# A gated delta-rule layer: streams of a chunk told apart, GpSimd operations joined, and tokens ordered by step and block

## The edit

Four things change together. Before, three stores of q, k, v and one of beta count on one semaphore, and k, v and beta are loaded behind all four; after, each stream has its own semaphores, v and beta are stored and loaded first, and a load waits for its own store alone. The projections read the transposed input with a step of four tokens, so that within a chunk the columns stand by (step, block) and not by (block, step); GpSimd's and VectorE's reads of one step over the blocks then lie side by side, and ScalarE's staging puts the natural order back, with two instructions where one was in two of its three copies. On GpSimd three products of queries and keys become two, and two pairs of small products in each output group become one instruction each. VectorE finishes k ahead of q. Some semaphores of the set-up are merged.

```diff
+            def k_in(c):
+                sp.wait_ge(k_stored, 16 * (c + 1))
+                if c:
+                    sp.wait_ge(staged, 6 * c)
+                    sp.wait_ge(qk_products, 2 * c)
...
+            def v_in(c):
+                sp.wait_ge(v_stored, 16 * (c + 1))
+                if c:
+                    sp.wait_ge(pre, PRE_OPS * (c - 1) + BS + 1)
...
             for i in range(NCH - 1):
-                if ahead:
-                    pairs_in(i + 1)
+                k_in(i + 1)
...
                 if prep:
-                    pairs_out(i + 2)
+                    v_out(i + 2)
+                    beta_out(i + 2)
+                    v_in(i + 2)
+                    beta_in(i + 2)
+                    k_out(i + 2)
+                    q_out(i + 2)
...
-            by_step = wv[:].rearrange("p f (n j) -> p f j n", j=BS)
-            k_step = pin[:, 0].rearrange("p d (n j) -> p d j n", j=BS)
-            q_step = q_p[:].rearrange("p d (n j) -> p d j n", j=BS)
+            by_step = wv[:].rearrange("p f (j n) -> p f j n", j=BS)
+            k_step = pin[:, 0].rearrange("p d (j n) -> p d j n", j=BS)
+            q_step = q_p[:].rearrange("p d (j n) -> p d j n", j=BS)
...
-                pool.wait_ge(kv_loaded, 16 * 3 * (c + 1))
+                pool.wait_ge(k_loaded, 16 * (c + 1))
+                pool.wait_ge(beta_loaded, 16 * (c + 1))
...
-                tt(qk[:, :, 0], q_step[:, :, 0], k_step[:, :, 0], ALU.mult).then_inc(qk_products, 1)
-                tt(qk[:, :, 1:3], bc(q_step[:, :, 1], 2, 2), k_step[:, :, 2:4], ALU.mult).then_inc(qk_products, 1)
-                tt(qk[:, :, 3], q_step[:, :, 2], k_step[:, :, 3], ALU.mult).then_inc(qk_products, 1)
+                tt(qk[:, :, 0:2], q_step[:, :, 0:2], k_step[:, :, 0::2], ALU.mult).then_inc(qk_products, 1)
+                tt(qk[:, :, 2:4], q_step[:, :, 1:3], bc(k_step[:, :, 3], 2, 2), ALU.mult).then_inc(qk_products, 1)
...
-                for i in range(2):
-                    tt(later[:, i], u[:, n, :, 2 + i], bc(qdot[:, 1 + i, n], 2, HD), ALU.mult).then_inc(o_part, 1)
+                tt(later, u[:, n, :, 2:4].rearrange("p n m i -> p i n m"), bc(qdot[:, 1:3, n], 3, HD), ALU.mult).then_inc(o_part, 1)
...
-                for j, k in ((0, 0), (2, 3)):
-                    tt(oq[:, :, j, :, HD], u[:, n, :, k], bc(qdot[:, k, n], 2, HD), ALU.mult).then_inc(o_part, 1)
+                tt(oq[:, :, 0::2, :, HD].rearrange("p n j m -> p j n m"), u[:, n, :, 0::3].rearrange("p n m j -> p j n m"),
+                   bc(qdot[:, 0::3, n], 3, HD), ALU.mult).then_inc(o_part, 1)
...
-                nc.scalar.activation(nw[late].rearrange("p n a d j -> p (n a) d j"),
-                                     wv[:, 0:HD, t].rearrange("p d (x j) -> p x d j", j=2), ACT.Copy, scale=-1.0).then_inc(staged, 1)
+                steps = wv[:].rearrange("p f (a j n) -> p a n f j", a=BS // 2, j=2)
+                for a in range(BS // 2):
+                    last = nc.scalar.activation(nw[late][:, :, a], steps[:, a, n, 0:HD], ACT.Copy, scale=-1.0)
+                last.then_inc(staged, 1)
...
-                    last = nc.tensor.matmul(out_bank, wt[:, k], x[:, :, times], start=(p == 0), stop=(p == len(passes) - 1))
+                    last = nc.tensor.matmul(out_bank, wt[:, k], x[:, :, times].rearrange("p b (n j) -> p b j n", j=BS),
+                                            start=(p == 0), stop=(p == len(passes) - 1))
...
                 dve.wait_ge(norm_ready, c + 1)
+                tt(qkv[:, 1], qkv[:, 1], bank[:, KB, :], ALU.mult).then_inc(qk_ready, 1)
                 stt(qkv[:, 0], qkv[:, 0], QSCALE, bank[:, QB, :], ALU.mult, ALU.mult).then_inc(qk_ready, 1)
-                tt(qkv[:, 1], qkv[:, 1], bank[:, KB, :], ALU.mult).then_inc(qk_ready, 1)
```

More of the change, by code:

```diff
@@ L301, in build @@
                 for g in range(len(GROUPS))]
-        go, w_loaded, taps_ready = sem("go"), sem("w_loaded"), sem("taps_ready")
+        go, w_loaded = sem("go"), sem("w_loaded")
         pool_ready = sem("pool_ready")
@@ L323, in build @@
         norm_log, norm_ready, qk_ready = sem("norm_log"), sem("norm_ready"), sem("qk_ready")
-        qkv_stored, kv_loaded, q_loaded = sem("qkv_stored"), sem("kv_loaded"), sem("q_loaded")
+        q_stored, k_stored, v_stored, beta_stored = sem("q_stored"), sem("k_stored"), sem("v_stored"), sem("beta_stored")
+        q_loaded, k_loaded, v_loaded, beta_loaded = sem("q_loaded"), sem("k_loaded"), sem("v_loaded"), sem("beta_loaded")
         pre, kdot_ready, q_turned = sem("pre"), sem("kdot_ready"), sem("q_turned")
@@ L377, in build @@
         PRE_OPS = 2 + (BS - 1) + 2 * (BS - 1)
-        GROUP_OPS = BS + 6
+        GROUP_OPS = BS + 4
         NG = len(O_GROUPS)
@@ L440, in first_in @@
[L440 to L451, removed]
@@ L453, in pairs_out @@
-            def pairs_out(c):
-                one, two, three = held(sp, c + 1), held(sp, 2 * (c + 1)), held(sp, 3 * (c + 1))
-                sp.wait_ge(go, 1)
[L457 to L483, removed]
+            def store_qkv(c, z, stored):
+                sp.dma_start(s_qkv[c, z].rearrange("b p t -> p b t"),
+                             qkv[:, z, :].rearrange("p (b t) -> p b t", b=B)).then_inc(stored, 16)
+            def q_out(c):
+                sp.wait_ge(qk_ready, 2 * (c + 1))
+                store_qkv(c, 0, q_stored)
@@ new lines, in k_out, with v_out, beta_out @@
+            def k_out(c):
+                sp.wait_ge(qk_ready, 2 * c + 1)
+                store_qkv(c, 1, k_stored)
+            def v_out(c, first=False):
+                sp.wait_ge(silu_ready, 3 * c + (2 if first else 3))
+                store_qkv(c, 2, v_stored)
+            def beta_out(c):
+                sp.wait_ge(beta_ready, c + 1)
+                sp.dma_start(s_beta[c].rearrange("b h t -> h b t"),
+                             beta_T[:].rearrange("h (b t) -> h b t", b=B)).then_inc(beta_stored, 16)
@@ new lines, in k_in @@
+            def k_in(c):
[3 more added lines that the diff above has]
+                    sp.wait_ge(qk_products, 2 * c)
+                sp.dma_start(pin[:, 0].rearrange("p d t -> p (d t)"),
+                             s_qkv[c, 1].rearrange("b (h d) t -> (b h) (d t)", h=H)).then_inc(k_loaded, 16)
+            def v_in(c):
+                sp.wait_ge(v_stored, 16 * (c + 1))
+                if c:
+                    sp.wait_ge(pre, PRE_OPS * (c - 1) + BS + 1)
+                sp.dma_start(pin[:, 1].rearrange("p d t -> p (d t)"),
+                             s_qkv[c, 2].rearrange("b (h d) t -> (b h) (d t)", h=H)).then_inc(v_loaded, 16)
@@ L484, in q_in, with beta_in @@
+            def beta_in(c):
+                sp.wait_ge(beta_stored, 16 * (c + 1))
+                if c:
+                    sp.wait_ge(pre, PRE_OPS * (c - 1) + BS + 1)
+                sp.dma_start(beta_p[:], s_beta[c].rearrange("b h t -> (b h) t")).then_inc(beta_loaded, 16)
+            def q_in(c):
+                last, matched = held(sp, c), held(sp, 2 * c)
+                sp.wait_ge(go, 1)
+                sp.wait_ge(q_stored, 16 * (c + 1))
                 if due(last):
@@ L548, in _ @@
             sp.dma_start(wtap[:, 0:KC], d["conv"][:, 0:KC]).then_inc(taps_loaded[2], 16)
[L549 removed]
+            sp.dma_start(x_b[:].rearrange("p j d -> p (j d)"), d["x"][1]).then_inc(xb_loaded, 16)
             sp.dma_start(ident[:], d["ident"]).then_inc(prep_loaded, 16)
@@ L556, in _ @@
                 sp.dma_start(dst, src).then_inc(w_loaded, 16)
-            first_out()
+            v_out(0, first=True)
+            beta_out(0)
             first_x(2)
-            first_in()
-            first_q_out()
-            q_in(0)
-            pairs_out(1)
+            v_in(0)
+            beta_in(0)
+            k_out(0)
+            k_in(0)
+            q_out(0)
+            q_in(0)
+            v_out(1, first=True)
+            beta_out(1)
+            k_out(1)
+            q_out(1)
+            v_in(1)
+            beta_in(1)
             load_x(3)
             for i in range(NCH - 1):
-                ahead, prep, far, o = i + 1 < NCH, i + 2 < NCH, i + 4 < NCH, i - 1
-                if ahead:
-                    pairs_in(i + 1)
+                prep, far, o = i + 2 < NCH, i + 4 < NCH, i - 1
+                k_in(i + 1)
                 if i >= 3:
@@ L574, in _ @@
                     load_xr(o)
-                if ahead:
-                    q_in(i + 1)
+                q_in(i + 1)
                 if prep:
-                    pairs_out(i + 2)
+                    v_out(i + 2)
[4 more added lines that the diff above has]
+                    q_out(i + 2)
                 if far:
@@ L588, in _ @@
             heads_load(NCH - 1)
-            sp.wait_ge(qkv_stored, 16 * 4 * NCH)
+            sp.wait_ge(v_stored, 16 * NCH)
             sp.dma_start(qkv[:, 2], d["x"][NCH - 1]).then_inc(xr_loaded, 16)
@@ L807, in _ @@
             pool.wait_ge(pool_ready, POOL_ALL)
-            nc.gpsimd.memset(every[:], 1.0).then_inc(consts, 1)
```

(87 more changed lines are left out.)

20 lines of the change are left out of this document (3 added, 17 removed).

## What the kernel has to compute

```python
# q, k, v: 16 heads of 8; each is silu(short_conv(x @ W.T)) over 4 taps; q and k are l2-normed
def step(S, inp):
    q_t, k_t, v_t, b_t = inp
    v_new = (v_t - jnp.einsum('bhd,bhdm->bhm', k_t, S)) * b_t[..., None]
    S = S + jnp.einsum('bhd,bhm->bhdm', k_t, v_new)
    o_t = jnp.einsum('bhd,bhdm->bhm', q_t, S)
    return (S, o_t)
...
x = x + _L0_attn_a_ref(_layernorm(x), ...)
x = x + _L0_ffn_ref(_layernorm(x), ...)
x = x + _L0_attn_b_ref(_layernorm(x), ...)
x = x + _L0_ffn_ref(_layernorm(x), ...)
```

## Where the time went without the edit

| what | value |
|---|---|
| time, median of three | 920.2 us (919.88 to 926.3) |
| the profiled execution | 915.26 us, span 913.5 us |
| busy over the span: PE, DVE, ACT, POOL | 669.0, 597.1, 481.5, 478.1 us |
| the chain that ended last | PE 35%, ACT 15%, another core or an unknown queue 11%, issue 10%, DVE 10%, POOL 9%, DMA 7% |
| DVE busy in the page's 40 slices, tenths | 4679889999999999886654735482644714160324 |
| POOL busy in the same slices | 2049997989898989577043033306132243315060 |
| granted TensorE clock in the same slices | 9866679999999989999887877797888958695997 |

### Its profile

One profiled execution on the slowest core, in us unless ns is written; L12 is line 12 of the kernel. 1 busy time (PEld: TensorE's weight loads), 2 busy tenths in 40 slices (PEclk: granted clock), 3 DMA queues, 4 the chain that ended last, 5 costly groups with the idle time before them and its releaser, 6 DMA issues.

```text
span 913.5 us, 17645 instructions
## 1 busy us (share of the span) xinstructions
PE 669.0 (73%) x5488; PEld 530.5 (58%) x5488; DVE 597.1 (65%) x1698; ACT 481.5 (53%) x1270; POOL 478.1 (52%) x550
## 2 busy tenths in 40 slices
PE   5654558989898976777767886794877977681775
PEld 3432337767677765565555645583666756571755
DVE  4679889999999999886654735482644714160324
ACT  4974487979796956475452613452341613340422
POOL 2049997989898989577043033306132243315060
PEclk9866679999999989999887877797888958695997
DMA  5320404040403030102323333234242424242511
GB/s 189 84 72 12 107 13 107 13 118 14 118 11 107 11 106 13 58 1 90 108 71 90 93 103 92 80 97 116 66 130 85 138 59 132 75 131 79 162 49 41
DMA packets 106768, 74.02 MB, mean 81 GB/s; under 512 B 44992, under 2 KB 94656, under 8 KB 106432
## 3 DMA queue, kind: packets, MB, share of 16 engines
q1 hardware_dynamic: 102080, 63.58, 24.4%
q0 software_dynamic: 4608, 9.45, 3.5%
HBM read 45.47 MB, written 27.53 MB: 80 GB/s over the span
## 4 chain that ended last, share of the span: by engine, by line
PE 35%; ACT 15%; another core or an unknown queue 11%; issue 10%; DVE 10%; POOL 9%; DMA 7%; SPq 3%; DVEq 0%; POOLq 0%; ACTq 0%
PE bank L2134 5%; PE bank L2113 5%; PE bank L2006 4%; PE bank L2037 4%; POOL oq_mem L887 3%; PE bank L1748 2%; ACT prod_mem L1310 2%; ACT hid L1178 2%; DMA s_beta<-beta_T 2%; POOL kk L838 2%; DMA beta_p<-s_beta 2%; PE bank L1868 2%; PE bank L1840 1%; PE bank L2104 1%
## 5 line engine op out<-in xcount | busy, mean ns | idle before, releaser
L1840 PE MATMUL bank<-w,hid 128*128 128x128 f32 x768 | 98.3, 283 | 25.7 <-DVE y_even L2726 13.0
L1840 PEld LDWEIGHTS bank<-w,hid 128*128 128x128 f32 x768 | 93.6, 197 | 35.6 <-issue 12.8
L2134 PE MATMUL bank<-w,wv 128*128 x448 | 70.9, 308 | 45.2 <-ACT wv L1350 20.3
L887 POOL TENSOR_TENSOR oq_mem<-hist_mem,q_t 128x384 f32<-128x384 f32 (+1 forms) x96 | 101.6, 1100 | 0.0
L2986 DVE TENSOR_TENSOR hist_mem<-bank,causal 128x1024 f32<-128x1024 f32 x32 | 39.1, 1222 | 83.7 <-PE bank L2006 33.8
L2134 PEld LDWEIGHTS bank<-w,wv 128*128 128x128 f32 x448 | 62.4, 215 | 53.9 <-issue 53.4
L1178 ACT ACTIVATE hid<-bank 128x512 f32<-128x512 f32 x112 | 62.3, 593 | 48.5 <-PE bank L1820 29.9
L970 POOL DMA_INDIRECT qkv<-s_ys,back_at x32 | 30.4, 949 | 89.6 <-issue 48.3
L955 POOL DMA_INDIRECT s_xs<-xf,row_at x40 | 38.7, 966 | 72.5 <-DVE row_at L3053 43.0
L1343 ACT COPY sig<-bank 128x256 f32<-128x256 f32 x56 | 20.8, 374 | 94.9 <-remote 55.0
L945 POOL TENSOR_TENSOR x_in<-x_b,bo_rows 128x512 f32<-128x512 f32 x8 | 10.2, 1272 | 112.2 <-DVE oq_mem L3019 26.4
(11 more groups left out here) (303 smaller groups left out, 1878.4 us busy)
## 6 DMA issues: line engine op xcount, KB each, us to landing
hid<-in_w SPq DMA_DIRECT2D x72, 128.0 KB
s_qkv<-qkv SPq DMA_DIRECT2D x24, 256.0 KB, 3.4
pin<-s_xs SPq DMA_DIRECT2D x76, 64.0 KB
pin<-s_qkv SPq DMA_DIRECT2D x16, 256.0 KB, 2.8
kk<-in_w SPq DMA_DIRECT2D x30, 128.0 KB
s_ys<-q_p SPq DMA_DIRECT2D x28, 128.0 KB
s_ys<-q_t SPq DMA_DIRECT2D x28, 128.0 KB
s_xs<-zeros SPq DMA_DIRECT2D x40, 64.0 KB
```

Source lines behind the costliest of these rows:

```text
L887: tt(oq[:, :, j, :, 0:HD], s_at, bc(turned[:, n, j], 2, HD), ALU.mult).then_inc(o_part, 1)
L1840: last = nc.tensor.matmul(bank[:, y_bank(e, wide), tokens], hid[:, e % 2, f, tokens], w2[:, e, f], start=(f == 0), stop=(f == FC - 1))
L2134: last = nc.tensor.matmul(bank[:, XB, D * h:D * (h + 1)], hid_tile[p % 2][:, at:at + TILE], w2[:, bass.ds(experts[p][h], 1), f].rearrange( ...
```

## A guess before measuring

VectorE and GpSimd were taken as nearly full in the delta-rule loop. 6 us over the middle, 5 where the chain lies on GpSimd and 3 from the first solve make 14 less, 2 given back: 908 us, between 893 and 928.

## On the chip

Change in run time: +4.3%.

The change made the kernel slower: 957.3 us as the median of ten runs, beside 918.9 us for the kernel before, a ratio of 1.043 (95% interval 1.039 to 1.046). The forecast was 908 us. Ratios here are estimated from the fast runs of both kernels and can differ by some tenths of a per cent from the quotient of the medians. The profiled execution of after took 960.64 us, its span 958.9.

The account below looks back on a forecast made before the run.

Parts of the forecast that it names:

- the strongest way to the other side: TensorE's projections read the step of four at half speed: up to 9.4 us more a chunk, 935 us; slower any way 0.19.
- The rival: Half-speed strided projection reads on TensorE: some 5 of 9.4 us show in five chunks, 935 us; slower any way 0.19.
- Key products: GpSimd's key products in the delta-rule loop, with the steps unstrided: 1.3 us less a chunk.
- Solve: GpSimd's solve in the delta-rule loop, with the steps unstrided: 1.6 us less a chunk.
- Query products with one instruction fewer: GpSimd's query products, unstrided: 0.8 us less a chunk, plus one of seven dropped instructions at some 190 ns each.
- Joined products, six instructions fewer: On GpSimd, six of the seven instructions fewer a chunk; the seven together were put at 1.3 us.
- the chain had lain on GpSimd: From 333.49 to 376.66 us the chain lies on GpSimd, so some 5 us come out there.
- The halved wait for the loads: GpSimd's wait for the last loads at chunk starts, 26.6 us over seven chunks: separate streams halve it, 2 us more.
- The first solve on VectorE: The first solve, on VectorE, also loses its strides: some 3 us less.
- ScalarE's slack: The two extra copies in each ScalarE staging have half a chunk of slack.

## Review

### Why the prediction was wrong: the strided read had no term in the sum, and little of GpSimd's gain reached the time

The kernel went from 918.9 to 957.3 us where 908 was forecast. The main cause is the read of the transposed input with a step of four elements by TensorE's projections: put alone into the kernel before, it took the time from 917.3 to 955.0 us, 1.042 times, against 1.043 for the whole change. Below, the loop's eight chunks are counted from 0, and a chunk lasts from the start of the instruction with which VectorE carries the recurrence's state into it to the start of the next such one.

**The step that failed: what the strided read costs TensorE.** The prediction's sum held no term for it, and gave no reason for that; it stood as the strongest way to the other side, at half speed, with 935 us (908 and five times 5 are 933) and, as slower by any way, a chance of 0.19. Half speed was what came: one projection starts every 0.46 us instead of 0.24, for 39 matmuls 8.6 us more a chunk (forecast as a risk: 9.4). Its effect was sized too low even there. The rival let 5 us show in each of five chunks. With the step alone, 6.6 us a chunk showed in the four chunks (2 to 5) in which experts run on the same engine throughout, 2.0 in chunk 1, and 11.5 ahead of chunk 1, where the projections of three chunks run and which the forecast left out. The input's pattern belongs to a matmul's price as much as its size.

**It is the step, not the pattern.** With the input read as four quarters in runs of 16 neighbours, with as many dimensions, the median matmul took 425 ns and the kernel 920.4 us; with a step of two it took 637 ns and the kernel 958.7 (one run each, beside 404 ns and 917.3 us). The Trainium skill, SBUF — State Buffer (Door 1: The DMA port swizzle), gives lines of 16 bytes within which a step should be free, four elements of fp32 by its words. For what TensorE reads here the measurement differs and decides: two elements, 8 bytes, already cost 637 ns against 404.

**GpSimd's savings were sized right.** Key products: forecast 1.3 us a chunk, measured 1.26 (3468 to 2206 ns for the three). Solve: 1.6, measured 1.63 (9.33 to 7.70 us for the six). Query products with one instruction fewer: some 1.0, measured 1.15 (2.79 to 1.64 us). Joined products, six instructions fewer: some 1.1, measured 0.9. GpSimd's busy time in a middle chunk went from 43.5 to 39.0 us. For kernels on GpSimd's own cores, the Trainium skill, GPSIMD Engine Reference (7. Performance pitfalls for Q7 kernels), has reads with a step above 8 bytes cost half as much again for each element. The traces agree in direction: two strided inputs cost 3.8 ns an element where they now cost 2.1, one strided input of the solve's product 2.7 where it now costs 2.1.

**But the loop does not take them over.** The prediction let about 1 us a chunk of it through and 5 us at the end. The whole change took 957.3 us and the strided read alone 955.0, so beside the read the rest of the change brought nothing net. With the separate streams of q, k, v and beta and the joined GpSimd operations alone, the tokens in natural order, the middle chunk went from 46.9 to 46.4 us and the kernel from 917.8 to 911.7 (0.992 times). Of the 6.3 us by which that run's last chunk began earlier, 3.1 were there at chunk 1: half the gain is the start's. Chunk 6, from 324.5 us on, where the chain had lain on GpSimd and 5 us were forecast, gave 1.1 (44.4 to 43.3 us); in the whole change, with all of GpSimd's savings, it gave 2.1 (to 42.4), as no projections run in this chunk. In the middle chunks of the run with streams and joins alone GpSimd arrived earlier and waited for VectorE's key reduction, which stands at a fixed place in VectorE's list: 11.6 us in all where 3.3 stood. VectorE is busy 43.7 of 46.4 us, which leaves the chunk little to give. That VectorE's list would also hold back the other 3.6 us a chunk, which come mostly from the strides, is argued and not shown: no run had them in the middle chunks without a new cost elsewhere.

**The halved wait for the loads** came out so where nothing else interfered: 26.6 to 12.8 us with the streams and joins alone, 17.6 in the whole change.

**The first solve on VectorE** fell from 7.6 to 5.0 us, forecast 3 less, but the start shows no gain from it: chunk 1 began 2.9 us earlier in the whole change than with the strided read alone, and streams and joins, which leave that solve as it was, brought 3.1 by themselves.

**ScalarE's slack.** That the extra staging instructions have slack was right: with the copies split in the kernel before, the time was 919.5 us beside 917.8, a ratio of 0.999 (0.997 to 1.001), no difference. How much slack they have was not measured.

**The order costs even without TensorE.** With the projections reading in natural order and VectorE and ScalarE writing by (step, block), the kernel took 925.0 us, 1.009 times before, although GpSimd kept its shorter instructions; a chunk took about 50 us. Named in that trace are 1.1 us a chunk on VectorE (three gated products at 1041 ns, not 683), and on ScalarE 2.2 us more busy time a chunk, in the staging of k (595 ns, not 360), its split neighbours and beta's exponential (1043 ns, not 570). Two of its three middle chunks also had a granted TensorE clock of 0.93, the third 0.97, where before had 1.00 of 2.4 GHz; TensorE was busy 44.3 us a chunk there, and 41.6 before. How the 3.6 us divide among these was not tried and stays open. In the whole change, the chunks 2 to 5 are likewise 2.0 us longer than with the step alone (55.0 and 53.1 us), while chunk 1 begins 2.9 us earlier and chunks 1 and 6 are 1.0 and 2.0 us shorter; these nearly cancel.

### What to carry to other kernels

Give a matmul's moving input a step of one element and make a new order somewhere else, after first weighing what that place pays: here the same reordering cost TensorE 0.22 us for each of most of its 312 projection matmuls, and VectorE 0.36 us for each of three products a chunk. Before counting a faster engine's time as gain, find the next engine in the ring: GpSimd showed as 93% busy, yet in the runs with 4.5 us a chunk less on it the middle chunks became longer, and where it saved 0.9 us the chunk gave 0.5, beside a VectorE list that was as full and had a fixed order. A reordering touches every engine that reads or writes the data, so price each one's strides, and try the other parts of a bundle without it: the separate streams and joined operations alone were worth 0.8%.

### What the runs showed of the hardware that was not expected

The cost of the step has no gradation between two and four: 637 ns with a step of two, 643 with a step of four, 404 with one, for the same 512 columns. And it hardly depends on TensorE's clock. From 99 to 104 us the kernel before had a granted clock of 0.50 and its unstrided projections started 0.43 us apart, in the middle of the loop at 1.00 they started 0.24 apart. With the step of four alone they started 0.46 us apart at 1.00, still 0.46 apart from 92 to 93 us at 0.50, and, after the first, 0.46 apart from 110.5 to 116 us, where the granted clock was 0.63 on average. So the step costs 0.22 us a matmul at the higher clock (2.4 GHz) and some 0.03 at the lower (1.2 GHz). The first projections of the kernel before, from the second to the eighth, also stand 0.43 us apart, and from the ninth on 0.24, though the granted clock shows as 1.00 from 12 to 15.4 us; why stays open. With the step, that slower start doesn't show: 0.46 from the second on.
